# Routed experts of a decoder layer: eight expert tiles started before the last chunk is routed

**Profiler page.** The page is one execution under the profiler, slowest core; times in us unless marked ns, Lnnn a source line. Parts: engine busy times, 40 slices in busy tenths (PEclk is TensorE's granted clock), DMA queues, the critical chain, the costliest instruction groups (busy, mean ns, idle before and its releaser), DMA issues.

```text
span 1244.1 us, 28382 instructions
## 1 busy us (share of the span) xinstructions
PE 1179.5 (95%) x10786; PEld 683.0 (55%) x10786; DVE 873.5 (70%) x1566; ACT 793.1 (64%) x952; POOL 744.3 (60%) x512
## 2 busy tenths in 40 slices
PE   7999999999999999999999999799999999999992
PEld 3554233333333333333344444359999999999992
DVE  4455999999999999999547888734545556556654
ACT  4555999999999999999666666332222333333232
POOL 1234788888888878888536888644434444444431
PEclk9999999999999999999999999899999999999997
DMA  7698955595559555453267771666666877776762
GB/s 231 215 334 270 260 79 79 90 275 86 86 82 275 86 84 85 85 101 106 90 157 183 178 190 57 213 245 237 248 245 259 295 245 282 288 274 260 281 250 84
DMA packets 127264, 232.40 MB, mean 187 GB/s; under 512 B 31481, under 2 KB 71326, under 8 KB 126822
## 3 DMA queue, kind: packets, MB, share of 16 engines
q1 hardware_dynamic: 108456, 183.96, 50.9%
q0 software_dynamic: 14048, 35.61, 10.6%
q10 hardware_dynamic: 4622, 10.96, 2.8%
HBM read 107.94 MB, written 48.47 MB: 126 GB/s over the span
## 4 chain that ended last, share of the span: by engine, by line
PE 66%; DVE 16%; issue 6%; POOL 5%; ACT 4%; DMA 3%; SPq 0%; ACTq 0%; DVEq 0%; POOLq 0%
PE xp_ps_h L2530 20%; PE xp_ps_y L2540 10%; PE sa_sum L716 9%; PE sa_o L730 9%; DVE sa_probs L770 8%; PE sa_factor L716 4%; PE qp_ps L320 3%; POOL sorted L1171 2%; ACT sa_probs L796 2%; PE qp_ps L347 1%; DMA kstack<-qp_parts 1%; PE xp_ps_x L2519 1%; DVE sa_o_out L748 1%; PE cb_misc L1333 1%; PE cb_misc L1313 1%
## 5 line engine op out<-in xcount | busy, mean ns | idle before, releaser
L770 DVE TENSOR_TENSOR sa_probs<-sa_sum,sa_strips 128x1024 f32<-128x1024 f32 x352 | 413.2, 1219 | 41.5 <-PE sa_sum L716 40.8
L820 POOL TENSOR_TENSOR sa_probs<-sa_probs,sa_factors 128x1024 f32<-128x1024 f32 x160 | 383.4, 2396 | 92.6 <-ACT sa_probs L790 92.6
L796 ACT ACTIVATE sa_probs<-sa_probs 128x1024 f32<-128x1024 f32 (+1 forms) x256 | 342.8, 1383 | 0.0
L2530 PEld LDWEIGHTS xp_ps_h<-arena,big 128*128 128x128 f32 x2272 | 264.7, 192 | 5.0 <-issue 0.7
L2530 PE MATMUL xp_ps_h<-arena,big 128*128 128x128 f32 x2272 | 265.3, 275 | 1.0 <-issue 0.5
L730 PE MATMUL sa_o<-sa_probs,sa_v 128*17 128x512 f32 x2048 | 264.8, 592 | 0.8 <-POOL sa_probs L820 0.6
L716 PE MATMUL sa_sum<-sa_qk 97*32 97x512 bf16 x2816 | 200.3, 380 | 11.7 <-DVE sa_probs L770 4.9
L716 PEld LDWEIGHTS sa_sum<-sa_qk 97*32 97x32 bf16 x2816 | 62.9, 95 | 228.8 <-DVE sa_probs L770 131.4
L790 ACT ACTIVATE sa_probs<-sa_factor 128x1024 f32<-128x1024 f32 x160 | 164.2, 1026 | 2.6 <-PE sa_factor L716 1.5
L2477 POOL DMA_INDIRECT arena<-sorted,ro_row_of x71 | 88.9, 1252 | 121.2 <-DVE xp_weight_of L2607 108.9
L2540 PE MATMUL xp_ps_y<-big,arena 128*128 x568 | 134.5, 380 | 1.2 <-DVE arena L2612 1.2
(11 more groups left out here) (261 smaller groups left out, 1338.5 us busy)
## 6 DMA issues: line engine op xcount, KB each, us to landing
big<-big SPq DMA_DIRECT2D x142, 512.0 KB
sa_qk<-qstack SPq DMA_DIRECT2D x90, 128.0 KB
sa_qk<-kstack SPq DMA_DIRECT2D x90, 128.0 KB
sa_strips<-line SPq DMA_DIRECT2D x3, 3840.0 KB, 18.5
oT<-sa_o_out SPq DMA_DIRECT2D x32, 256.0 KB, 2.4
big<-y_two SPq DMA_DIRECT2D x14, 512.0 KB, 5.9
kstack<-qp_parts SPq DMA_DIRECT2D x48, 128.0 KB, 3.4
qstack<-qp_parts SPq DMA_DIRECT2D x48, 128.0 KB
```

The lines of the kernel that those rows point to most:

```text
L770: nc.vector.tensor_tensor(probs[s % RING][:, 2 * half:2 * half + 2, :], ps_sum[sums_before(s, half) % 2][:, :, :], strips[hg % 2][:, 2 * h ...
L796: nc.scalar.activation(probs[s % RING][:, 0:heads, :], probs[s % RING][:, 0:heads, :], ACT.Exp, scale=0.25).then_inc(exp_done, 1)
L820: nc.gpsimd.tensor_tensor(probs[s % RING][:, 2:4, :], probs[s % RING][:, 2:4, :], factors[hg % 2][:, :, c1 - CH:c1][:, :, ::-1], ALU.mult) ...
L2530: last = nc.tensor.matmul(ps_h[parity % 2][:, n, m * P:(m + 1) * P], w_now[s % WRING][:, n, k, m * P:(m + 1) * P], xT[parity % 2][:, k, :] ...
```

**Timings so far.**

| | before |
|---|---|
| median of 3 runs | 1246.46 us (1245.96 to 1248.89) |
| profiled execution | 1245.86 us, span 1244.1 us |
| PE busy | 1179.5 us (95%) |
| DVE busy | 873.5 us (70%) |
| ACT busy | 793.1 us (64%) |
| POOL busy | 744.3 us (60%) |
| PE's share of the chain that ended last | 66% |

**Reference program.**

```
x = layernorm(x + self_attention(x))        # 4 x 1024 tokens, D = 256, 16 heads
x = layernorm(x + cross_attention(x, ctx))  # 77 keys
x = layernorm(x + experts(x))

def experts(x):                             # E = 8, HID = 512, top 2, low rank R = 16
    scores = softmax(x @ Wg.T)
    weights, chosen = top_k(scores, 2);  weights /= weights.sum()
    W1' = W1 + B1 A1;  W3' = W3 + B3 A3;  W2' = W2 + B2 A2
    y_e = (silu(x W1'_e + b1_e) * (x W3'_e + b3_e)) W2'_e + b2_e
    return sum over the two chosen experts of weight * y_e
```

**Modification.** Eight tiles that the counts of chunks 0 to 2 show to be full are taken first: after the ranks of chunk 2 the counts so far are kept (`early_count`), and VectorE makes the first eight entries of the table from them (`early_ends` behind chunk 5's turn, `early_tables` behind chunk 6's). `experts` may start on these eight as soon as the verdict is there. The last chunk's norm, gate, choice, ranks, table and its scatters move from `cross_block` into `experts`, among the tiles 0 to 7. The identity products with W2 are dropped: TensorE makes the low-rank product alone, and VectorE adds it to W2 in place (eight additions of 128x1024), one of them ahead of the flag and seven among the first tiles, the last chunk's residual sum and chunk 6's places ahead of those seven. The loads of W2 start earlier, in another order. PSUM banks of `cross_block` are kept for `experts`, some SBUF areas move, the biases of `out` load at tile 2, and the sums of chunks 0 and 1 of the result move to later tiles.

```diff
+EARLY, EARLY_COUNTED = 8, 2
+OPEN_LOW = 3
 def w2_pairs():
-    return [(q, i, m) for q, i in ((1, 0), (0, 0), (0, 1), (1, 1)) for m in range(2)]
+    return [(q, i, m) for q, i in ((0, 0), (0, 1), (1, 0), (1, 1)) for m in range(2)]
...
+def low_products(nc, f2, banks, u):
+    q, i, m = w2_pairs()[u]
+    for mm in range(2):
+        for r in range(2):
+            rows = slice(32 * (2 * i + r), 32 * (2 * i + r) + 32)
+            a = (2 * m + mm) * P
+            last = nc.tensor.matmul(banks[r][:, mm * D:(mm + 1) * D], f2[rows, q, a:a + P], f2[rows, q, 2 * D:3 * D],
+                                    start=True, stop=True)
+    return last
+
+def add_low(nc, w2, products, u):
+    q, i, m = w2_pairs()[u]
+    own = w2[:, 4 * q + 2 * i:4 * q + 2 * i + 2, 2 * m:2 * m + 2, :].rearrange("p r m c -> p r (m c)")
+    return nc.vector.tensor_tensor(own, products, own, ALU.add)
+
+def early_count(nc, ro, ps):
+    return nc.tensor.matmul(ps[:, TT * RANKS:(TT + 1) * RANKS], ro["ones"][:, :], ro["before"][:, EARLY_COUNTED, :],
+                            start=True, stop=True)
...
+def early_ends(nc, step, ro, ea):
+    order = ro["order"][:, :]
+    shape = [P, EARLY, E_]
+    step(nc.vector.tensor_tensor(ea["both"], ea["counts"][:, 0:E_], ea["counts"][:, E_:RANKS], ALU.add))
+    step(nc.vector.tensor_scalar(ea["as_int"], ea["both"], 0.0, None, ALU.add))
+    step(nc.vector.tensor_scalar(ea["shifted"], ea["as_int"], 7, None, ALU.arith_shift_right))
...
+def early_tables(nc, step, ro, ea):
+    shape = [P, EARLY, E_]
+    tile_index = ea["index"].unsqueeze(2).to_broadcast(shape)
+    step(nc.vector.tensor_tensor(ea["begun"], ea["begin"].unsqueeze(1).to_broadcast(shape), tile_index, ALU.is_le))
+    step(nc.vector.tensor_tensor(ea["open"], ea["end"].unsqueeze(1).to_broadcast(shape), tile_index, ALU.is_gt))
...
+    return nc.vector.tensor_copy(ro["tile_expert"][:, 0:EARLY], ea["expert"][0:1, :])
...
 # cross_block, tensor
+                if n == NCH - 1:
+                    low_rank2(0)
                 turn_outputs(n, (2, 3))
             ranks(NCH - 2)
-            low_rank2(0)
             low_rank2(1)
-            turn_x2(NCH - 1)
-            gate(NCH - 1)
-            turn_gates(NCH - 1)
             pe.wait_ge(verdict, 1)
...
-            ranks(NCH - 1)
             low_rank2(2)
-            low_rank2(3)
-            pe.wait_ge(verdict, 2)
-            nc.tensor.matmul(bank("verdict", NCH, 0)[:, P:P + TABLES * NT], ones[0:NT, :], diagonal_of(scratch),
-                             start=True, stop=True).then_inc(misc_filled, 1)
-            for u in range(4, 8):
-                low_rank2(u)
 # cross_block, vector
+                if n == 5:
+                    early_ends(nc, step, ro, ea)
+                if n == 6:
+                    early_tables(nc, step, ro, ea).then_inc(ro["tables_made"], 1)
             choose_experts(NCH - 2)
             divide(NCH - 1, range(TT))
-            summed = add_x1(NCH - 1)
-            moments2(NCH - 1, statistics2(NCH - 1, summed))
-            empty_ranks(NCH - 2)
-            weigh_rows(NCH - 2)
-            place_rows(NCH - 2)
-            normalise2(NCH - 1)
...
+            dve.wait_ge(f2_loaded, 32)
+            dve.wait_ge(late_filled, 1)
+            add_low(nc, w2, ps_l[0][:, :, :], 0).then_inc(late_copied, 1)
+            empty_ranks(NCH - 2)
             wait_filled(dve, "verdict", NCH, 0)
...
 # experts, gpsimd
+            pool.wait_ge(ro["tables_made"], 1)
+            for n in range(2):
+                pool.wait_ge(ro["scattered"][n], 16 * (NTT - cx["scattered_before"]))
+            for s in range(XRING):
+                gather(s)
+            scatter_chunk(LAST - 1, (0,))
+            root_of_last()
+            scatter_chunk(LAST - 1, (1, 2, 3))
+            gather(4)
+            gather(5)
+            scatter(0)
+            gather(6)
+            scatter(1)
+            scatter_chunk(LAST, range(TT))
+            gather(7)
+            scatter(2)
+            scatter(3)
+            pool.wait_ge(ro["tables_made"], 3)
+            for n in range(2):
+                pool.wait_ge(ro["scattered"][n], 16 * NTT)
+            for s in range(EARLY, NT + 5):
...
 # experts, tensor
+            low_rank2(3)
+            low_rank2(4)
             turn_x(0)
             hidden(0, 0)
+            low_rank2(5)
             turn_x(1)
-            pe.wait_ge(ro["late_copied"], 8)
+            pe.wait_ge(late_copied, 5)
+            hidden(1, 1)
+            turn_x2(0)
+            low_rank2(6)
+            turn_x2(1)
+            low_rank2(7)
+            gate()
+            turn_x(2)
+            pe.wait_ge(late_copied, 8)
             for s in range(NT):
-                if s + 1 < NT:
+                if 1 <= s < NT - 1:
                     hidden(s + 1, s + 1)
-                if s + 2 < NT:
+                if 1 <= s < NT - 2:
                     turn_x(s + 2)
+                if s == 4:
+                    spread_tables()
                 out(s, s)
+                if s == 0:
+                    turn_gates()
+                elif s == 1:
+                    ranks()
 # experts, vector
+            add_x1()
+            moments2()
+            weigh_rows(LAST - 1)
+            place_rows(LAST - 1)
+            add_low2(1)
+            add_low2(2)
+            add_low2(3)
+            add_low2(4)
+            dve.wait_ge(biases_loaded, 16)
+            gate_inputs(0)
+            normalise2()
+            gate_product(0)
+            add_low2(5)
+            gate_inputs(1)
+            add_low2(6)
+            gate_product(1)
+            add_low2(7)
+            add_gates()
+            dve.wait_ge(rows_loaded[0], 16)
             for s in range(NT):
-                if s + 1 < NT:
+                if 1 <= s < NT - 1:
                     gate(s + 1)
+                if s == 4:
+                    finish_tables()
                 out(s)
+                if s == 0:
+                    take_gates()
+                    choose_experts()
+                elif s == 1:
+                    weigh_rows(LAST)
+                    place_last()
+                elif s == 2:
...
+                    count_tiles(nc, step, ro, tb)
+                elif s == 3:
+                    pick_tiles(nc, step, ro, tb, ident).then_inc(verdict, 1)
```

More of the change, by code:

```diff
@@ L45 @@
 CROSS_BOUND = 1.05 * HD ** -0.5 * D ** 0.5
-ARENA = 8800
+ARENA = 9273
+LATE_AT = 5689
 F13_AT = 4 * (CH // P) * (D + 2) - HPG * S
@@ L955, in misc_uses @@
         order += [("q", n + 1, k) for k in range(KT) if before]
-    order += [("rank", NCH - 2, 0), ("x2T", NCH - 1, 0), ("x2T", NCH - 1, 1), ("gate", NCH - 1, 0), ("gateT", NCH - 1, 0),
-              ("verdict", NCH, 0),
-              ("rank", NCH - 1, 0)]
+    order += [("rank", NCH - 2, 0), ("verdict", NCH, 0)]
     return {use: i for i, use in enumerate(order)}
+TAIL_USES = {use: i for i, use in enumerate(("x2T0", "x2T1", "gate", "gateT", "rank", "table"))}
 def low_pairs():
@@ new lines, with __init__ @@
+class Tables:
+    def __init__(self, scratch):
+        space, groups = CrossSpace(scratch), NCH * E_
+        self.picked, self.diagonal = space.take(P, TABLES), space.take(NT, TABLES, NT)
+        self.begun, self.hot = space.take(P, groups), space.take(P, groups)
+        self.part, self.jumps = space.take(P, TABLES, groups), space.take(P, TABLES, groups)
+        self.counts, self.count_i = space.take(P, NCH, 2, E_), space.take(P, 2 * groups).bitcast(I32)
+        self.both, self.tiles, self.earlier, self.fresh = (space.take(P, NCH, E_) for _ in range(4))
+        self.ends = [space.take(P, NCH, E_) for _ in range(2)]
+        self.firsts = space.take(P, NCH)
+        self.row, self.valid = (space.take(P, NT) for _ in range(2))
@@ L1128, in tabulate, with pick_tiles @@
+def pick_tiles(nc, step, ro, tb, ident):
+    lane = ro["tokens"][:, 0:1]
+    earlier, jumps = tb.earlier, tb.jumps
+    a, b = tb.fresh, tb.ends[0]
     for shift in (1, 2, 4):
@@ new lines, in take_rows @@
+def take_rows(nc, step, ro, tb, table):
+    lane = ro["tokens"][:, 0:1]
+    step(nc.vector.tensor_scalar(tb.valid, table[:, 1, :], lane, None, ALU.is_gt))
+    step(nc.vector.tensor_tensor(tb.row, tb.valid, table[:, 0, :], ALU.mult))
+    step(nc.vector.tensor_tensor(tb.row, tb.row, ro["dummy"][:, :], ALU.add))
+    step(nc.vector.tensor_copy(ro["row_of"][:, EARLY:], tb.row[:, EARLY:]))
+    step(nc.vector.tensor_scalar(ro["code"][:, EARLY:], table[:, 2, EARLY:], -17.0 / 16, 17.0 / 16 * E_, ALU.mult, ALU.add))
@@ new lines, in early_space @@
+def early_space(stage):
+    space = CrossSpace(stage)
+    views = {"counts": space.take(P, RANKS)}
+    for name in ("both", "full", "end", "begin", "jumps", "index", "base", "expert", "row"):
+        views[name] = space.take(P, E_)
+    for name in ("as_int", "shifted"):
+        views[name] = space.take(P, E_).bitcast(I32)
+    for name in ("upto", "part", "begun", "open"):
+        views[name] = space.take(P, EARLY, E_)
+    return views
```

(131 more changed lines are left out.)

423 lines of the change are left out of this document (239 added, 184 removed).

**Estimate beforehand.** The path to the first expert tile was taken to be bound by the last chunk's routing, not TensorE. 15 - 3.5 - 1.5 - 2 = 8 us gained gave 1238.5 us, between 1231 and 1244.5.

**After the run.** The edit cost 0.68% of the run time.

The changed kernel takes 1256.12 us (median of 6 runs, 1252.55 to 1258.28) against 1246.45 us of the kernel before (6 runs): ratio 1.0068, 95% interval 1.0051 to 1.0085. It is slower, by 9.7 us between the medians, where 8 us of gain had been forecast. The profiled execution took 1258.28 us, the longest of the six, with a span of 1256.5 us; so differences read from its trace are 2 to 3 us larger than those of the medians. The counts kept at chunk 2's ranks, from which the eight early tiles are found, are those of chunks 0 and 1, and not of chunks 0 to 2.

What follows compares the result with a forecast made beforehand.

Steps and rivals of the forecast that it cites:

- earlier first output product: First expert tile: its first output product starts near 822 in place of 837.54, 15 us earlier.
- low clock: First hidden product: TensorE waits on VectorE from about 797 to 804, so the low clock costs 3 to 4 us.
- early table functions: VectorE ahead of the flag: two functions' 22 steps of 0.20 us, where VectorE is in the chain, cost 1 to 2 us.
- routing among the tiles: Tiles 0 to 4: some 14 us of routing steps against about 2.8 us of slack per tile cost 2 us.
- the forecast 796: End of the last chunk's work ahead of the tiles: the flag is set near 796 us and tiles start from there.
- VectorE's own work ahead of the first gate: Behind the flag: last chunk's sum and moments, chunk 6's places and four W2 additions take some 11 us.
- time saved ahead of the first output product reaches the end whole: Expert tiles: TensorE is busy all the time behind 840, so an earlier first output product shortens the run equally.
- The slower ending: Among the tiles: VectorE's queue holds TensorE at the low clock and scatters delay gathers; about 1252 us, chance 0.06 for slower.
- GpSimd's scatters delaying gathers: Expert tiles: the last chunk's scatters delay gathers 7 and 8, together with VectorE's queue giving back the whole gain.

**Why the prediction was wrong.**

The prediction was that the change gains 8 us: 15 us by an earlier first output product, less 3.5 us of low clock, 1.5 us for the early table functions and 2 us for the routing among the tiles. Measured, it loses 9.7 us (ratio 1.0068, interval 1.0051 to 1.0085). The main cause is the table work on VectorE, at two places where TensorE stood right behind it. With all table entries given as data in place of computed, the same schedule took 1242.14 us, 14.0 us less than the change and 4.9 us less than the kernel before. Of the 17.7 us between forecast and measurement some 11 us are this table work, which cost 14.0 us and was priced at 3.5. The other 6.6 us are missing with all entries given too, where the forecast's terms leave a gain of 11.5 us and 4.9 us were measured.

- **The early functions (priced at 1 to 2 us): the term that failed worst.** Added alone to the kernel before, they made it 10.2 us slower (1257.26 against 1247.02 us). Taken out of the change, with their eight entries given, they gave 7.4 us back (1248.70 us). The prediction counted 22 steps of 0.20 us, 4.4 us in all, said itself that VectorE is in the chain there, and priced them at 1 to 2 us without a reason. In the kernel before, VectorE makes 34.7 of the 60 us of the chain from 740 to 800, so its steps had little slack. In the change they took 4.5 and 2.8 us, and about 5.2 of these 7.3 us reached the norm of chunk 6, which came 5.6 us later than before (785.74 against 780.15; 0.4 us of it stood ahead of the functions). The rest cost nothing: one of the steps took 2.28 us, but the kernel before has a step of 1.48 us at the same time (749.07), the next one like it taking 0.19, and a wait of 0.86 us of VectorE for TensorE went away. TensorE waited 2.58 us for the norm, and its granted clock then fell to 0.50. In the change's profile chunk 7's two groups of turning products took 1.94 and 1.97 us in place of 1.07 and 1.19, and the flag came 11 us behind the forecast 796. From chunk 6's norm to the flag it was 21.3 us; with the early entries given it was 15.5 us and the flag came at 795.35. How much of this the clock costs on average is open: with the same work ahead of the flag and only the later entries given, the clock came back sooner and that stretch took 17.2 us. TensorE was busy for 38.52 of the 40 us from 740 in the kernel before; that did not mean that it set the pace. The chain did say who did.

- **The routing among the tiles (priced at 2 us).** With the table's later entries given, the kernel took 1247.78 us, 8.3 us less. The prediction set 14 us of routing against five tiles with 2.8 us of slack each and let nearly all of it cancel. Slack does not pool like that: `pick_tiles`, which ends the search for the table's entries, sits in one tile, and the product that spreads the table stands ahead of that tile's output product in TensorE's order, so TensorE waited 3.50 us for it at one point. The output product behind it took 3.78 us in place of 1.89, and the next hidden product 4.63 in place of 3.73.

- **The first output product at 822 us.** The prediction put it 26 us behind the flag, and took 3.5 us more off for the low clock. With all entries given and the flag at 794.48, as forecast, it started at 828.91, 34.4 us behind the flag, and 8.6 us earlier than before (837.54). VectorE's own work ahead of the first gate had the size forecast, 10.4 us (800.61 to 811.05) against some 11. What was left out is the branch behind the flag: VectorE stood 4.97 us between its branch and its first operation there. In the kernel before, VectorE's first operation behind the branch had waited 16.56 us for TensorE's products anyway, so a slow start there cost nothing. The trace with all entries given has five packets of the instruction queues in the 6 us behind the flag, and none in the 6.6 us ahead of it. The Trainium skill, "Runtime: NRT & Kernel Launch", section "Instruction fetch mechanics", says that a branch taken to a target outside the pages at hand stalls until the code has been fetched; the packets and the 4.97 us fit that, but no run here took the fetch away, so the cause of that stall stays open.

- **The low clock at the tiles' start (priced at 3.5 us).** The mechanism was forecast, and its size about right: kept busy by ten idle products around the branch, on top of five in the last chunk, TensorE had 1.00 from 810 to 820 us in place of 0.50, its first hidden product took 3.84 us in place of 6.50, and the kernel 1249.92 us; with the five alone it took 1253.88. The difference of 4.0 us is not clear of the scatter of these runs by itself, but the first output product also started 29.6 us behind the flag in place of 33.2, which is 3.6 us of its own. The Trainium skill, "TensorE: Matmul & The Clock Gate", section "What's actually happening", has it that the clock is gated down unless activity releases it; the runs agree, as adding work of no use made the kernel 6.2 us faster than the change. What the low clock cost inside the last chunk alone is not settled: the five products there took 4.56 us in a gap of 2.58, and the time with them (ratio 1.0068, interval 1.0042 to 1.0094) can't be told from the change's.

- **What held, and what held in part.** The prediction said that time saved ahead of the first output product reaches the end whole. For lost time the kernel before with the early functions added bears this out: its first hidden product starts 9.5 us late and takes 1.6 us longer, and its last output product is 11.1 us late (1232.29 against 1221.19). For saved time it held in part: with all entries given the first output product was 8.6 us earlier and the last 5.7 us, since the first tile alone took 7.4 us in place of 5.5, with its output product at the low clock (3.44 us in place of 1.89). In the change itself the first output product is 3.2 us late and the last 13.1 us (1234.26 against 1221.19). The slower ending that the prediction named, VectorE's queue holding TensorE at the low clock among the tiles, comes near the second of the two losses and leaves out the first, which lay ahead of the tiles. Its other half, GpSimd's scatters delaying gathers, showed no wait of TensorE's.

**What to carry to other kernels.**

Before adding steps to an engine, look at whether it is in the chain of waits there and not at how busy the others are: two engines can both be near the limit, and small steps of the one that leads cost most of their length (here 5.2 of 7.3 us) and can then cost the clock of the one that waits. A price below the plain sum of the steps needs a reason, such as a wait that the steps can fill. Work moved among pipelined tiles has to fit the slack of the tile it stands in, and no product that waits for it should stand ahead of that tile's own products in TensorE's order. Where a new schedule makes a branch the first thing on the critical path, allow for what each engine takes to get going behind it.

**What the runs showed of the hardware.**

- Behind the same branch, VectorE's first operation came 4.57 us (the change), 5.98 (all entries given), 6.27 (early entries given) and 4.25 us (later entries given) after its last one. The DMA share in these waits was 0.48, 0.86, 0.84 and 0.72. The two long waits go with the two highest shares, but the shortest does not go with the lowest. That they are linked is not shown.
- Behind a wait of 2.58 us TensorE's granted clock fell to 0.50 and, in the change's profile, stayed there up to the wait behind the flag, for some 20 us that kept it 8 to 9 of 10 us busy; in the run with the later entries given, with the same work ahead of the flag, it was back within some 5 us. So the price of one gap varied by 4 us at the flag between two profiles. The length of a wait alone does not tell either: behind a wait of 1.49 us at 765.49 the change's eight turning products took 1.09 us, at the upper clock, and behind one of 1.48 us at the same place, in the kernel before with the early functions added, they took 1.97.
- One VectorE step behind chunk 5 is long in every profile looked at, whatever step it is: 1.48 us at 749.07 in the kernel before, where the next one like it takes 0.19, and 2.28 us at 748.63 in the change. Its cause is not shown.
